# An adaLN transformer block: the evictions of the q, k and v projections move from ScalarE to VectorE

### What is the reference?

```python
h = _layernorm(x) * (1 + ca) + sa
q = (h @ Wq + bq).reshape(Bsz, Tl, NH, HS).transpose(0, 2, 1, 3)
k = (h @ Wk + bk)...                     # the same for k and v
v = (h @ Wv + bv)...
q = apply_rope(q)
k = apply_rope(k)
attn = softmax(einsum('bhqd,bhkd->bhqk', q, k) * HS ** -0.5)
attn = attn * tril                       # the mask comes after the softmax
out = einsum('bhqk,bhkd->bhqd', attn, v)
x = x + ga * (out @ Wo + bo)
...                                      # then the feed-forward network
```

### What was edited?

The functions `evac_qk` and `evac_v` move from ACT's list to DVE's, as a `tensor_scalar` (multiply and add, or add) in place of an activation. In rounds 0, 2 and 3 of each step they stand first in DVE's list, ahead of the round's maxima. Before the loop, those of the first step go from between ACT's weight conversions to between DVE's rotary operations.

```diff
@@ ACT
-            def evac_qk(m, which):
-                ...
-                nc.scalar.activation(qk_raw[:, which, :], (pr if m else (pr, s_bank[2])[which])[:], ACT.Identity,
-                                     bias=t["cols"][:, col:col + 1], scale=(SCORE_SCALE, 1.0)[which]).then_inc(s["pr_free"], 1)
-            def evac_v(m):
-                ...
             split_hi(1)
-            act.wait_ge(s["bias_scaled"], 1)
-            evac_qk(0, 0)
             split_hi(2)
-            evac_qk(0, 1)
-            evac_v(0)
...
                         if not late:
                             evac_probs(u0 - 3)
-                    if q == 0 and m < M - 1:
-                        evac_qk(m + 1, 0)
-                    if q == 2 and m < M - 1:
-                        evac_qk(m + 1, 1)
-                    if q == 3 and m < M - 1:
-                        evac_v(m + 1)
                     if late:
                         evac_probs(u0 - 3)
@@ DVE
+            def evac_qk(m, which):
+                dve.wait_ge(s["pr_done"], pr_use("qk"[which], m) + 1)
+                if m:
+                    dve.wait_ge(s["rotated"], 2 * (m - 1) + which + 1)
+                col = (R_BQ, R_BK)[which] + m % G
+                nc.vector.tensor_scalar(qk_raw[:, which, :], (pr if m else (pr, s_bank[2])[which])[:],
+                                        (SCORE_SCALE, 1.0)[which], cols[:, col:col + 1],
+                                        ALU.mult, ALU.add).then_inc(s["pr_free"], 1)
+
+            def evac_v(m):
+                dve.wait_ge(s["pr_done"], pr_use("v", m) + 1)
+                if m:
+                    dve.wait_ge(s["turned"], turned("v", m - 1))
+                nc.vector.tensor_scalar(v_wide[:], (pr if m else vo)[:], cols[:, R_BV + m % G:R_BV + m % G + 1], None,
+                                        ALU.add).then_inc(s["pr_free"], 1)
...
             dve.wait_ge(s["tables_loaded"], 16 * 2)
+            dve.wait_ge(s["bias_scaled"], 1)
+            evac_qk(0, 0)
             rope_swap(0, 0)
             rope_sin(0, 0)
+            evac_qk(0, 1)
             rope_swap(0, 1)
             rope_sin(0, 1)
             split_lo(2)
+            evac_v(0)
...
                 for q in range(NT):
                     u0 = m * U + q * HG
+                    if q == 0 and m < M - 1:
+                        evac_qk(m + 1, 0)
+                    if q == 2 and m < M - 1:
+                        evac_qk(m + 1, 1)
+                    if q == 3 and m < M - 1:
+                        evac_v(m + 1)
                     dve.wait_ge(s["sc_done"], m * NT + q + 1)
                     for h in range(HG):
```

More of the change, by code:

```diff
@@ L524, in evac_norm @@
                                      scale=t["modc"][:, 1, kb, b:b + 1]).then_inc(s["turn_free"], 1)
-            def evac_qk(m, which):
[L527 to L530, removed]
-                nc.scalar.activation(qk_raw[:, which, :], (pr if m else (pr, s_bank[2])[which])[:], ACT.Identity,
-                                     bias=t["cols"][:, col:col + 1], scale=(SCORE_SCALE, 1.0)[which]).then_inc(s["pr_free"], 1)
-            def evac_v(m):
-                act.wait_ge(s["pr_done"], pr_use("v", m) + 1)
-                nc.scalar.activation(v_wide[:], (pr if m else vo)[:], ACT.Identity,
-                                     bias=t["cols"][:, R_BV + m % G:R_BV + m % G + 1]).then_inc(s["pr_free"], 1)
             def evac_turned_v(m):
```

### What does the profiler show before the change?

One profiled execution on the slowest core, in us unless ns is written; L12 is line 12 of the kernel. 1 busy time (PEld: TensorE's weight loads), 2 busy tenths in 40 slices (PEclk: granted clock), 3 DMA queues, 4 the chain that ended last, 5 costly groups with the idle time before them and its releaser, 6 DMA issues.

```text
span 1111.6 us, 15515 instructions
## 1 busy us (share of the span) xinstructions
PE 1026.9 (92%) x5637; PEld 763.5 (69%) x5637; DVE 631.4 (57%) x1042; ACT 473.2 (43%) x1089; POOL 304.7 (27%) x421
## 2 busy tenths in 40 slices
PE   4699999999999977997699999999999999999997
PEld 2456666656566644764388888888888888888886
DVE  5668777877866754366344444443444434444587
ACT  3388888888888785465321111111111111111100
POOL 1357656766674752354400000000000000000000
PEclk9899999999999986999799999999999999999999
DMA  7101132120112001651131010010100101000042
GB/s 289 77 1 49 48 112 71 48 86 11 48 68 77 10 11 65 219 206 41 40 112 57 1 38 20 3 55 1 39 19 13 45 1 38 19 1 1 18 153 76
DMA packets 29635, 63.57 MB, mean 57 GB/s; under 512 B 1836, under 2 KB 6256, under 8 KB 28024
## 3 DMA queue, kind: packets, MB, share of 16 engines
q1 hardware_dynamic: 26744, 56.27, 14.4%
q10 hardware_dynamic: 2688, 6.29, 1.5%
q0 software_dynamic: 128, 0.03, 0.0%
HBM read 45.80 MB, written 16.79 MB: 56 GB/s over the span
## 4 chain that ended last, share of the span: by engine, by line
PE 48%; DVE 1%; DMA 1%; issue 0%; SPq 0%; DVEq 0%
PE bank L1435 31%; PE bank L1453 15%; PE bank L908 1%; DMA raw_ug<-in_L_ffn_W_gate 1%; PE bank L916 1%; PE bank L913 1%; DVE last_y L1552 0%; DVE acc L1556 0%; DVE acc L1538 0%; DVE act_f L1508 0%; DVE acc L1541 0%; SPq L1397 0%; DVE pair_x_hi L1514 0%; SPq L1400 0%; DVEq L1555 0%
## 5 line engine op out<-in xcount | busy, mean ns | idle before, releaser
L775 DVE TENSOR_REDUCE neg_max<-bank 128x1 f32<-128x512 f32 x256 | 158.9, 683 | 99.5 <-PE bank L397 99.5
L1486 ACT ACTIVATE act_f<-bank,ffn_scale 128x512 f32<-128x512 f32 x64 | 44.1, 689 | 324.3 <-PE bank L1435 324.3
L584 ACT ACTIVATE probs<-bank,neg_max 128x512 f32<-128x512 f32 x256 | 175.2, 702 | 11.7 <-DVE neg_max L775 11.5
L1508 DVE SCALAR_TENSOR_TENSOR act_f<-bank,ffn_scale,act_f 128x512 f32<-128x512 f32 x64 | 48.0, 751 | 227.9 <-PE bank L1435 227.9
L421 PEld LDWEIGHTS bank<-ident,probs 128*128 128x128 f32 x640 | 73.2, 145 | 94.5 <-issue 75.5
L562 ACT ACTIVATE probs_t<-bank 128x128 f32<-128x128 f32 (+3 forms) x256 | 106.7, 443 | 52.3 <-PE bank L421 51.5
L421 PE MATMUL bank<-ident,probs 128*128 128x128 f32 x640 | 107.8, 289 | 22.2 <-ACT probs_t L562 20.8
L854 POOL TENSOR_SCALAR_AFFINE_SELECT probs_t<-probs_t 128x128 f32<-128x128 f32 x256 | 81.4, 322 | 135.7 <-ACT probs_t L562 134.4
L1527 DVE TENSOR_TENSOR acc<-bank,acc 128x512 f32<-128x512 f32 x112 | 77.2, 690 | 53.8 <-PE bank L1453 53.7
L1453 PE MATMUL bank<-wdn_hi,pair_x_hi 128*128 128x512 f32 x256 | 103.7, 405 | 2.2 <-DVE last_y L1552 2.2
L1435 PE MATMUL bank<-h_hi,wug_hi 128*128 128x512 f32 x256 | 101.3, 396 | 1.8 <-DVEq L1496 1.8
(11 more groups left out here) (203 smaller groups left out, 1836.6 us busy)
## 6 DMA issues: line engine op xcount, KB each, us to landing
wdn<-in_L_ffn_W_down SPq DMA_DIRECT2D x4, 1024.0 KB, 5.1
tile_b<-in_L_wmod SPq DMA_DIRECT2D x4, 1024.0 KB, 5.2
attn_d<-attn_out SPq DMA_DIRECT2D x16, 256.0 KB, 2.1
wd_d<-wdn SPq DMA_DIRECT2D x4, 1024.0 KB, 3.8
xs<-in_L_attn_x SPq DMA_DIRECT2D x4, 1024.0 KB, 6.6
x_d<-xs SPq DMA_DIRECT2D x16, 256.0 KB, 3.2
raw_dn<-wd_d SPq DMA_DIRECT2D x8, 512.0 KB, 3.2
raw_ug<-in_L_ffn_W_up SPq DMA_DIRECT2D x8, 512.0 KB, 3.7
```

What stands on the lines that cost most here:

```text
L584: nc.scalar.activation(probs[:, u % HG, :], s_bank[u % HG][:], ACT.Exp, bias=neg_max[:, m % 2, u:u + 1], accum_out=row_sum[:, m % 2, u:u + ...
L775: nc.vector.tensor_reduce(neg_max[:, m % 2, u:u + 1], s_bank[h][:], AX.X, ALU.max, negate=True).then_inc(s["neg_max_done"], 1)
L1486: nc.scalar.activation(act_f[:, ib % 2, :], g_bank[ib % 2][:], ACT.Silu, scale=fs[:, 1, e * EB + ib:e * EB + ib + 1]).then_inc(s["silu_don ...
L1508: nc.vector.scalar_tensor_tensor(out=f, in0=u_bank[ib % 2][:], scalar=fs[:, 0, e * EB + ib:e * EB + ib + 1], in1=f, op0=ALU.mult, op1=ALU. ...
```

### How long did it take before?

| what | before |
|---|---|
| time, median of 3 runs | 1111.73 us (1111.02 to 1113.6) |
| the profiled execution's own time; its span | 1113.3 us; 1111.6 us |
| PE busy, whole span | 1026.9 us, 92% |
| DVE busy | 631.4 us, 57% |
| ACT busy | 473.2 us, 43% |
| POOL busy | 304.7 us, 27% |
| mean granted PE clock | 0.97 of full speed |

### What happened to the run time?

About level: a run takes 0.24% more time than it did.

The changed kernel takes 1114.34 us (median of 18 runs, 1112.74 to 1115.62), the kernel before 1111.49 us (18 runs, 1109.45 to 1113.6). The ratio is 1.0024 with a 95% interval of 1.0017 to 1.0032: slower by 2.85 us, between 1.9 and 3.6 us.

The account below looks back on a forecast made before the run. The prediction took PE to set the pace in attention, busy 56.78 of 60 us. From 1111.7 us it took 1.5 us of shorter PE waits, giving 1110.2 us, between 1106.5 and 1113.5.

Parts of the forecast that it names:

- The step that failed: On DVE, ahead of the maxima: a 1.47 us idle wait for the scores would hold an eviction of 0.68 us.
- a round trip: In attention, PE to ACT to PE: most of PE's 19.8 us of waits for ACT, left alone by the change.
- some tenths in the rounds: Gain in rounds where ACT's copy follows an eviction without a pause; part of about 1 to 2 us in all.
- part of PE's waits for exponentials: Gain from the part of PE's 3.9 us of waits that lies behind an eviction; within about 1 to 2 us.
- the projection is done before the scores: In the attention rounds: the projection ends before the scores, so an eviction of 0.68 us on DVE seldom delays the maxima.
- The way to the other side: DVE late from rotary and norm work: maxima held up to 0.68 us, loss 8 us, 1118 us; slower's chance 0.13.
- the forecast gain of 1.5 us: Whole kernel: less waiting of PE in attention takes 1.5 us off 1111.7 us, giving 1110.2 us.

### Why was the prediction wrong?

The main cause: three of the 48 evictions, those of k in round 2 of steps 2, 6 and 10, landed on DVE in the rounds in which DVE had no pause. They made the scores of the next round start 0.70, 0.73 and 0.71 us late, 2.1 us in all. With these three put back on ACT the kernel took 1111.94 us (ratio to the kernel before 0.9999, 0.9988 to 1.0011); with these three alone on DVE it took 1114.83 us (1.0024, 1.0015 to 1.0033), as slow as the whole change.

Point by point:

- The step that failed: that on DVE the eviction also falls in a pause, since DVE idled 1.47 us in the round that was read, and that the maxima therefore seldom start later. It was read off one round, and DVE's work differs from round to round. Of the 45 evictions in the loop, 37 meet a pause of 0.78 us or more ahead of the maxima in the trace of the kernel before, five meet one of 0.35 to 0.51 us, which moved no later round; three meet none at all, and these three are the loss. In the third step of each of the first three sequences DVE splits two normed blocks at the end of round 1, each by a cast and a subtraction, and beside POOL's work those of the second block are slowed to 1.49 and 1.64 us (0.42 and 0.69 us for the first). The kernel before showed the sign: there the maxima followed the splits with no idle time, ACT waited 1.02 us for them, and the scores 0.28 us for ACT. DVE already set the pace in those rounds.
- That most of PE's waits for ACT are a round trip (transpose, copy, next transpose) which a lighter ACT leaves alone, because the evictions stood in pauses of ACT: right. ACT's waits for PE's transposes rose from 43.9 to 70.4 us, and PE's waits for ACT's copies stayed at 15.9 us.
- That some tenths in the rounds and part of PE's waits for exponentials come back, 1 to 2 us: wrong in size. From step 1 on nothing came back that stayed. The gain is 0.27 us in step 0. Of this 0.17 us lies behind the first scores, where the first exponential no longer follows an eviction and the load of its table, and starts at 46.85 instead of 47.12 us; all four kernels with the first step's evictions on DVE show it. The 0.10 us ahead of the first scores is no firm gain: in two of these kernels, with the same first step, they start 0.75 and 0.80 us earlier than before. PE's waits of scores for exponentials fell from 3.9 to 2.8 us only because in the three late rounds another wait, for a PSUM bank, took their place.
- That the projection is done before the scores, and so an eviction on DVE can only hold back the maxima: incomplete. The eviction also frees the one PSUM bank that PE's next projection wants, and PE waited 0.83 us for it. The held-back maxima account for 0.66 us of the 0.73 us in step 6 by themselves; the late bank ran beside them and ended some 0.07 us later. With the three evictions moved ahead of the splits the wait for the bank was gone, and 0.52 us stayed in each step, as a wait of 0.73 us for exponentials, so removing the late bank alone leaves most of the loss.
- The way to the other side that the prediction named, maxima held back where DVE comes late from norm work, is what happened, at 0.7 us a time; it was priced at a quarter of the 48 evictions and occurs in three. A count of the rounds with an eviction in which the maxima show no idle time ahead, which the trace of the kernel before allowed, would have set 3 x 0.68 us, 2.0 us, against the forecast gain of 1.5 us, and so given the right sign, if narrowly.

Why DVE came late is shown too: with one of POOL's two pieces of that round moved to the next, and every eviction left on DVE, the kernel took 1110.59 us (0.9989, 0.9978 to 1.0).

One thing stays open. The three delays less the gain at the start are 1.9 us, the lower end of the measured 1.9 to 3.6 us. In the profile of the changed kernel another 1.12 us is lost in step 14, where PE's granted clock is at half for longer. More than that is won back behind the attention, where the clock is 0.88 instead of 0.83 between 420 and 480 us: the changed kernel is 3.0 us behind at the last scores and 0.3 us behind by 450 us. How much of this the median holds, single profiles can't tell, and no kernel was run for it. The mean granted clock of whole runs gives no hint of a difference: its median is 0.972 for the kernel before (35 runs) and 0.9725 for the changed one (18 runs).

### What carries over to other kernels?

Before moving work to an engine that looks idle, look at that engine's pause in every distinct round of the loop, not in one and not in the mean: here undoing three of 48 moves took back 2.4 of the 2.85 us. Ask of the moved instruction what it releases (here the bank of the next projection) as well as what it now delays (here the maxima), since both can be the late one. And where an engine is late, look at what slows it: here one piece of POOL's work moved by a round took back what the moved evictions had cost.

### What did the runs show of the hardware?

DVE's operations on SBUF slowed beside POOL's. In step 6 of the kernel before, the cast that began while a piece of POOL was running took 1.49 us instead of 0.42, and the subtraction that did so took 1.64 us instead of 0.69; with POOL's second piece moved away the subtraction was back at 0.69 us. What had begun first kept its time: the first subtraction there began 0.09 us ahead of POOL's first piece and took 0.69 us, while that piece took 1.73 us, where pieces that began alone took 1.29 us.

The Trainium skill says why, in "SBUF — State Buffer", section "Who interferes with whom": a port pair is shared by the two engines as an exclusive lock, and a DVE instruction with two SBUF inputs (beside an instruction of POOL that reads SBUF), or in a two-port mode, contends for it, one with at most one SBUF input outside those modes does not. The trace agrees where it can show it: the evictions of q and k, which read PSUM, took 0.739 to 0.753 us on DVE in all 32 cases, whether a tensor operation of POOL ran beside them (20 cases) or not. In which mode the casts ran no row shows. On ACT the same evictions took 0.682 to 0.739 us.

PE's granted clock fell to half in step 14 of every kernel, during or soon after a standstill of PE of 3.1 us behind a late round of maxima, but not for equally long. The windows view, in the kernel before:

```profile
394.00:397.00 3.00, 2.86 (x13) 2.05 (x10) 2.60 (x6) 2.33 (x7) 2.42 (x4) 0.50 0.02 5
397.00:400.00 3.00, 3.00 (x17) 2.35 (x16) 1.36 (x2) 2.23 (x8) 2.29 (x4) 0.94 0.00 0
```

and in the changed kernel:

```profile
394.00:397.00 3.00, 2.32 (x10) 0.60 (x10) 0.43 (x1) 1.60 (x6) 2.69 (x3) 0.50 0.00 0
397.00:400.00 3.00, 2.86 (x10) 2.09 (x11) 2.95 (x6) 2.32 (x8) 1.81 (x3) 0.50 0.03 5
```

The clock, third from the right, is 0.50 of full speed (1.2 of 2.4 GHz) in the first row before, and in both rows after. The scores of round 2 took 2.09 us instead of 1.26, and the step lost 1.12 us. What decides between the two is not settled here. A difference of this size is therefore better read round by round than from two spans.
